# Other PSUM banks for the q/k products and the last tiles, the group norm's weight and bias on VectorE, and new instruction orders

### What is the reference?

```python
h = concat(token_table[ids], category_table[ids])            # 1024 x 256 per core
X = layernorm(h)
Q, K = xpos(X @ W_Q), xpos(X @ W_K, downscale=True)          # rotation with a growing / falling amplitude
V = X @ W_V
scores = (Q @ K.T) * D                                       # D[n, m] = gamma ** (n - m), 0 for m > n
Y = scores @ V
Yn = (Y - mean(Y)) / sqrt(var(Y) + 1e-5) * gn_weight + gn_bias   # mean and var over the 32 of a head
gate = X @ W_G; gate = gate * sigmoid(gate)
h = h + (gate * Yn) @ W_O
q_lhs, q_rhs = int8(layernorm(h)), int8(rhs)                 # rounded by each row's / column's largest value
h = h + (q_lhs @ q_rhs) * lhs_scale * rhs_scale
```

### Which lines change?

q/k products of tiles 1, 2, 4 and 5 go to the two banks of Y; the transposes of the quantised rows go to the q/k bank; the last three output products go to the score banks and one quantised product to the shared bank. The group norm's weight is multiplied in with the scale on VectorE and its bias added with the gate, each as two instructions per tile, and GpSimd's affine step falls away. The q/k weights come in one transfer, and the transfers of the V and gate weights and of the rotation tables wait for gathers. All orders but that of the stores are new; on GpSimd the first `rstd1` stands after the third gather, and the hand-placed table load `load_rsqrt` comes later on ScalarE. The core of the diff:

```diff
+QK_BANK = (0, 1, 2, 0, 1, 2, 0, 0)
+OUT_BANK = (-1, -1, -1, -1, -1, 0, 1, 2)
+ACC_BANK = (3, 3, 3, 3, 3, 3, -1, 3)
...
     "tensor": """
-        transpose_x 0  project_qk 0  project_qk_rest 0  project_v 0  transpose_x 1  project_qk 1  gate_product 0
-        project_qk_rest 1  project_v 1  gate_product 1  transpose_x 2  transpose_qk 0  project_qk 2  transpose_x 3
...
-        output 5  transpose_q 3  variance 7  transpose_q 4  ffn 3  output 6  transpose_q 5  ffn 4  output 7  ffn 5
-        transpose_q 6  ffn 6  transpose_q 7  ffn 7""",
+        transpose_x 0  project_qk 0  project_qk_rest 0  transpose_x 1  project_v 0  project_qk 1  project_qk_rest 1
+        gate_product 0  project_v 1  transpose_x 2  gate_product 1  project_qk 2  project_v 2  transpose_x 3
+        update 0  project_qk_rest 2  project_qk 3  gate_product 2  project_qk_rest 3  transpose_x 4  transpose_qk 0
+        project_v 3  project_qk 4  transpose_x 5  project_v 4  gate_product 3  transpose_qk 1  project_qk 5
...
+        transpose_qk 7  recall 6  retain 6  scores 7  variance 6  output 4  recall 7  retain 7  ffn 2  output 5
+        variance 7  transpose_q 3  output 6  transpose_q 4  ffn 3  output 7  transpose_q 5  ffn 4  transpose_q 6
+        ffn 5  transpose_q 7  ffn 6  ffn 7""",
     "vector": """
-        centre_v 0  stats1 0  aggregate1 0  split_qk 0  normalise1 0  stats1 1  aggregate1 1  split_low 0  split_v 0
...
+        split_qk 0  stats1 0  aggregate1 0  stats1 1  aggregate1 1  normalise1 0  centre_v 0  split_low 0
+        normalise1 1  split_v 0  stats1 2  stats1 3  aggregate1 2  aggregate1 3  split_low 1  rotate 0  stats1 4
+        shift1 2  split_low 2  stats1 5  aggregate1 4  rotate 1  aggregate1 5  stats1 6  split_low 3  shift1 3
...
+        residual 5  row_maximum 5  scale_y 7  row_scale 5  gate_y 7  residual 6  row_inverse 5  row_maximum 6
+        dequantise 3  row_scale 6  residual 7  row_inverse 6  row_maximum 7  row_scale 7  row_inverse 7  dequantise 4
+        dequantise 5  dequantise 6  dequantise 7  add_result 7""",
     "scalar": """
-        high_of_qk 0  high_of_v 0  high_of_g 0  split_high 0  split_high 1  copy_v 0  gate 0  normalise1 2
...
-        copy_qk 2  gate 7  load_rsqrt 0  copy_scores 0  copy_qk 3  copy_scores 1  copy_scores 2  square_y 0
...
+        copy_v 7  gate 7  copy_scores 0  copy_qk 2  copy_scores 1  square_y 0  copy_qk 3  rstd_y 0  copy_qk 4
+        square_y 1  copy_qk 5  rstd_y 1  copy_scores 2  copy_scores 3  quantise 0  copy_scores 4  square_y 2
+        square_y 3  rstd_y 2  sum_squares 0  copy_q 0  rstd_y 3  copy_scores 5  copy_qk 6  rstd2 0  sum_squares 1
+        quantise 1  load_rsqrt 0  rstd2 1  copy_scores 6  square_y 4  sum_squares 2  copy_q 1  square_y 5  rstd2 2
...
     "gpsimd": """
-        gather 0  gather 1  gather 2  gather 3  gather 4  gather 5  rstd1 0  split_gate 0  rstd1 1  gather 6
-        add_rotated 0  rstd1 2  gather 7  add_rotated 1  rstd1 3  add_rotated 2  rstd1 4  add_rotated 3
...
+        gather 0  gather 1  gather 2  rstd1 0  gather 3  rstd1 1  gather 4  split_gate 0  rstd1 2  gather 5  gather 6
+        add_rotated 0  gather 7  rstd1 3  double_mean 0  add_rotated 1  rstd1 4  add_rotated 2  add_rotated 3
+        mask_scores 0  add_rotated 4  add_rotated 5  mask_scores 1  double_mean 1  mask_scores 2  mask_scores 3
+        add_rotated 6  mask_scores 4  double_mean 2  double_mean 3  add_mean 0  add_mean 1  scale2 0  mask_scores 5
+        add_result 0  add_rotated 7  scale2 1  mask_scores 6  scale2 2  add_mean 2  add_mean 3  double_mean 4
+        add_result 1  mask_scores 7  scale2 3  add_result 2  add_mean 4  add_mean 5  scale2 4  add_mean 6  scale2 5
...
-        ps_out = bank_t[:, 0:D + 1]
...
-        ps_acc = bank_s[:, 3, D:]
-        ps_qt = ps_acc.rearrange("p (c n) -> p c n", n=P)
+        ps_row = bank_s[:, 3, D:]
+        ps_qt = bank_qk[:, 0:D].rearrange("p (c n) -> p c n", n=P)
+
+        def ps_qk(t):
+            return bank_qk[:, :] if QK_BANK[t] == 0 else bank_y[:, QK_BANK[t] - 1, :]
+
+        def ps_out(t):
+            return bank_t[:, 0:D + 1] if OUT_BANK[t] < 0 else bank_s[:, OUT_BANK[t], 0:D + 1]
+
+        def ps_acc(t):
+            return bank_t[:, 0:D] if ACC_BANK[t] < 0 else bank_s[:, ACC_BANK[t], D:]
...
             sp.dma_start(ids_sb[:, :], ids).then_inc(loaded_ids, 16)
+            sp.wait_ge(gathered[0], 16)
             sp.dma_start(wv_sb[:, :, :], w_v).then_inc(loaded_v, 16)
+            sp.wait_ge(gathered[1], 16)
+            load_rot(0)
             sp.dma_start(wg_sb[:, :, :], w_g).then_inc(loaded_g, 16)
-            sp.wait_ge(gathered[0], 16)
-            load_rot(0)
-            sp.wait_ge(gathered[1], 16)
+            sp.wait_ge(gathered[2], 16)
             load_rot(1)
             sp.wait_ge(gathered[4], 16)
...
-            def affine_y(t):
-                after(loaded_cols, 16)
-                after(yn_done, t + 1)
-                after(z_done, t - RING + 1)
-                for g in range(HG):
-                    half = slice(g * P, g * P + P)
-                    ins = nc.gpsimd.tensor_scalar(ya[:, t % RING, half], yn[:, t % RING, half], cols_sb[:, g:g + 1],
-                                                  cols_sb[:, HG + g:HG + g + 1], ALU.mult, ALU.add)
-                ins.then_inc(ya_done, 1)
...
             def scale_y(t):
+                after(loaded_cols, 16)
                 dve.wait_ge(y_rstd_done, t + 1)
-                after(ya_done, t - RING + 1)
-                nc.vector.tensor_tensor(yn[:, t % RING, :], ps_y(t), y_rstd[:, t % RING, :], ALU.mult)\
-                  .then_inc(yn_done, 1)
+                after(z_done, t - RING + 1)
+                for g in range(HG):
+                    half = slice(g * P, g * P + P)
+                    ins = nc.vector.scalar_tensor_tensor(yn[:, t % RING, half], ps_y(t)[:, half], cols_sb[:, g:g + 1],
+                                                         y_rstd[:, t % RING, half], ALU.mult, ALU.mult)
+                ins.then_inc(yn_done, 1)
 
             def gate_y(t):
-                dve.wait_ge(ya_done, t + 1)
+                dve.wait_ge(yn_done, t + 1)
                 after(gate_done, 2 * (t // 2) + 2)
                 after(out_done, t - RING + 1)
-                nc.vector.tensor_tensor(zT[:, t % RING, :, :], ya[:, t % RING, :].rearrange("p (g n) -> p g n", n=P),
-                                        gates[:, t // 2, :, t % 2, :], ALU.mult).then_inc(z_done, 1)
+                for g in range(HG):
+                    ins = nc.vector.scalar_tensor_tensor(zT[:, t % RING, g, :], yn[:, t % RING, g * P:g * P + P],
+                                                         cols_sb[:, HG + g:HG + g + 1], gates[:, t // 2, g, t % 2, :],
+                                                         ALU.add, ALU.mult)
+                ins.then_inc(z_done, 1)
...
+            def bank_of(name, t):
+                return {"project_qk": QK_BANK, "recall": (0, 1) * HPG, "output": OUT_BANK, "ffn": ACC_BANK}[name][t]
+
+            def bank_qk_read():
+                after(rotated, issued["project_qk@0"])
+                after(q_copied, issued["transpose_q"])
+
+            def bank_y_read(b):
+                after(rotated, issued["project_qk@1" if b == 0 else "project_qk@2"])
...
             def project_qk(t):
-                after(rotated, t)
+                if QK_BANK[t] == 0:
+                    bank_qk_read()
+                else:
+                    bank_y_read(QK_BANK[t] - 1)
+                    after(yn_done, issued["recall@0" if QK_BANK[t] == 1 else "recall@1"])
                 after(hi_done, t + 1)
                 after(high_qk, 1)
                 for k in range(KC):
-                    pe.matmul(bank_qk[:, :], xT_hi[:, t, k, :], wqk_hi[:, k, :], start=(k == 0), stop=False)
+                    pe.matmul(ps_qk(t), xT_hi[:, t, k, :], wqk_hi[:, k, :], start=(k == 0), stop=False)
...
             def output(t):
                 after(wo_centred, 1)
-                bank_t_read()
+                if OUT_BANK[t] < 0:
+                    bank_t_read()
+                else:
+                    bank_s_read(OUT_BANK[t])
                 pe.wait_ge(z_done, t + 1)
...
             def transpose_q(t):
-                bank_s_read(3)
+                bank_qk_read()
...
             def ffn(t):
                 after(rhs_fetched, 1)
-                bank_s_read(3)
+                if ACC_BANK[t] < 0:
+                    bank_t_read()
+                else:
+                    bank_s_read(ACC_BANK[t])
                 pe.wait_ge(q_copied, t + 1)
...
-            for half in (slice(0, D), slice(D, 2 * D)):
-                act.dma_start(wqk_sb[:, :, half], w_qk[:, :, half]).then_inc(loaded_qk, 16)
+            act.dma_start(wqk_sb[:, :, :], w_qk).then_inc(loaded_qk, 16)
```

(92 more changed lines are left out.)

53 lines of the change are left out of this document (6 added, 47 removed).

### Where does the old version spend its time?

The page is one execution under the profiler, slowest core; times in us unless marked ns, Lnnn a source line. Parts: engine busy times, 40 slices in busy tenths (PEclk is TensorE's granted clock), DMA queues, the critical chain, the costliest instruction groups (busy, mean ns, idle before and its releaser), DMA issues.

```text
span 88.7 us, 2149 instructions; the slowest of 8 cores (86.6 to 88.7 us)
## 1 busy us (share of the span) xinstructions
PE 72.4 (82%) x798; PEld 57.0 (64%) x798; DVE 51.8 (58%) x131; ACT 44.1 (50%) x110; POOL 50.9 (57%) x86
## 2 busy tenths in 40 slices
PE   4998003997999999999998997999899999766420
PEld 4997002776979899989665765776576667423100
DVE  0006926576747498971182056779775777979430
ACT  0500801002378456654974590759548786567310
POOL 4477896607690752000089474809968887494620
PEclk9999995559999999999999999999999999999975
DMA  0798593720027989300000000000001020101311
GB/s 2 116 236 290 86 301 152 199 68 0 0 65 199 298 163 319 141 8 0 0 7 0 7 4 0 7 0 4 7 0 59 0 67 0 59 0 59 118 59 59
DMA packets 4233, 7.01 MB, mean 79 GB/s; under 512 B 640, under 2 KB 2560, under 8 KB 4224
## 3 DMA queue, kind: packets, MB, share of 16 engines
q1 hardware_dynamic: 3296, 5.32, 21.8%
q0 software_dynamic: 384, 1.05, 4.2%
q10 hardware_dynamic: 544, 0.52, 2.2%
HBM read 5.84 MB, written 1.05 MB: 78 GB/s over the span
## 4 chain that ended last, share of the span: by engine, by line
PE 62%; POOL 12%; DVE 11%; issue 7%; ACT 2%; DMA 2%; DVEq 0%; POOLq 0%
POOL h L341 8%; PE bank_t L714 7%; PE bank_s L638 7%; PE bank_s L649 7%; PE bank_s L678 6%; PE bank_qk L620 5%; PE bank_qk L628 4%; PE bank_qk L623 4%; PE bank_y L700 4%; PE bank_y L689 3%; PE bank_t L657 3%; POOL ya L383 3%; PE bank_y L707 3%; PE bank_s L612 3%; DVE zT L535 2%
## 5 line engine op out<-in xcount | busy, mean ns | idle before, releaser
L367 POOL TENSOR_TENSOR qk_rot<-rot_cos,rot_sin 128x512 f32<-128x512 f32 x8 | 10.2, 1277 | 17.1 <-PE bank_t L667 10.4
L341 POOL DMA_INDIRECT h<-in_table,ids_sb x8 | 9.4, 1178 | 3.5 <-DMA ids_sb<-in_ids 1.8
L383 POOL TENSOR_SCALAR ya<-yn,cols_sb 128x128 f32<-128x128 f32 x16 | 7.1, 453 | 6.8 <-DVE yn L528 6.7
L714 PE MATMUL bank_t<-wo_sb,zT 128*128 128x257 f32 x32 | 8.8, 395 | 0.9 <-DVE zT L535 0.5
L792 ACT CAST xT_hi<-bank_s 128x256 fp32r<-128x256 f32 x8 | 3.0, 373 | 11.0 <-PE bank_s L612 10.9
L746 PE MATMUL bank_t<-zeros 128*128 128x128 f32 x40 | 7.4, 372 | 1.1 <-DVE zeros L571 1.1
L612 PE MATMUL bank_s<-ident,xhat 128*128 128x128 f32 x16 | 3.6, 310 | 5.7 <-DVE xhat L489 5.7
L503 DVE TENSOR_TENSOR rot_cos<-bank_qk,rot_sb 128x512 f32<-128x512 f32 x8 | 5.5, 690 | 4.6 <-PE bank_qk L628 2.9
L806 ACT COPY sT<-bank_s 128x768 f32<-128x768 f32 x8 | 6.4, 802 | 3.5 <-PE bank_s L678 3.4
L535 DVE TENSOR_TENSOR zT<-ya,gates 128x256 f32<-128x256 f32 x8 | 6.1, 764 | 3.1 <-POOL ya L383 3.1
L746 PEld LDWEIGHTS bank_t<-zeros 128*128 128x128 f32 x40 | 7.2, 284 | 1.1 <-DVE zeros L571 1.1
(11 more groups left out here) (93 smaller groups left out, 182.4 us busy)
## 6 DMA issues: line engine op xcount, KB each, us to landing
rot_sb<-in_rot_t SPq DMA_DIRECT2D x8, 384.0 KB, 6.7
out<-h SPq DMA_DIRECT2D x8, 128.0 KB, 1.7
wqk_sb<-in_w_qk ACTq DMA_DIRECT2D x2, 256.0 KB
wv_sb<-in_w_v SPq DMA_DIRECT2D x1, 256.0 KB
wg_sb<-in_w_g SPq DMA_DIRECT2D x1, 256.0 KB
wo_sb<-in_w_o SPq DMA_DIRECT2D x1, 256.0 KB, 4.3
rhs_sb<-in_rhs SPq DMA_DIRECT2D x1, 256.0 KB, 4.5
h<-in_table,ids_sb POOLq DMA_INDIRECT x8, 4.4
```

Source lines behind the costliest of these rows:

```text
L341: pool.indirect_dma_start(h0[:, t, 0:D], None, table, bass.IndirectOffsetOnAxis(ap=ids_sb[:, t:t + 1], axis=0))\
L367: nc.gpsimd.tensor_tensor(qk_rot[:, t % DEEP, :], rot_cos[:, t % RING, :], rot_sin[:, t % RING, :], ALU.add).then_inc(rot_added, 1)
L383: ins = nc.gpsimd.tensor_scalar(ya[:, t % RING, half], yn[:, t % RING, half], cols_sb[:, g:g + 1], cols_sb[:, HG + g:HG + g + 1], ALU.mult ...
L714: ins = pe.matmul(ps_out, zT[:, t % RING, k, :], wo_sb[:, k, :], start=(k == 0), stop=(k == KC - 1))
```

### How fast was the old version?

| what | us |
|---|---|
| time, median of 3 (lowest to highest) | 90.58 (90.47 to 90.86) |
| span of the profiled execution, slowest core | 88.7 |
| spans of the other cores | 86.6 to 88.4 |
| TensorE busy, of it | 72.4 |
| VectorE busy | 51.8 |
| GpSimd busy | 50.9 |
| ScalarE busy | 44.1 |

### Did it help?

New time over old: 0.969, so faster.

The kernel takes 87.7 us where it took 90.58 us: the ratio is 0.969 (95% interval 0.966 to 0.972), about 2.8 us less. (Two of the four executions, at 88.33 and 89.66 us, fell in a slower state that any kernel on all eight cores shows at times; all ratios here compare fast executions, of which this kernel had two, at 87.67 and 87.69 us.) The span of the slowest core falls from 88.7 to 85.9 us, but the cores, which lay within 2.1 us of one another, now lie 5.3 us apart.

The account below looks back on a forecast made before the run. Limits: TensorE waiting for the first tile, then TensorE busy, then a tile-by-tile end. Terms -2.2 - 0.3 + 0.5 - 0.5 - 1.6 + 0.4 = -3.7 us from 90.58 us gave 86.9 us, range 84.3 to 90.0 us.

Parts of the forecast that it names:

- the start: Until TensorE's first normalised tile: earlier first rstd saves 2.2 us, less low-clock time 0.3 us; second tile returns 0.5 us.
- the dense middle: TensorE's nearly gapless stretch from 20 to 72.5 us: the other PSUM banks remove few waits, worth 0.5 us.
- the end: From 72.5 us, one tile after another: shorter group-norm step in the last chain saves 1.6 us, less 0.4 us.
- a table load that moved: Table load moved into the busy middle: costs 0.4 us, set against the 1.6 us gained in the tail.
- the slower second tile: Early tiles: gather 3 and the gate weights come later, so the second tile may give back 0.5 us.
- fewer weights beside the first gathers: At the start: value weights no longer load beside the first gathers, so rstd 0 may start even before 9.8 us.
- The rival that was named for "slower": Late gathers and gate weights starve tiles 1 to 3, second low-clock stretch, table load holds pieces; 91.8 us, slower chance 0.10.
- The four half-width VectorE instructions: Group norm in the tail: 0.3 us each, 1.2 us together, replacing scale, affine and gate at about 2.4 us.

### Why was the prediction right, and which of its steps missed?

The forecast was 86.9 us with a range of 84.3 to 90.0 us; 87.7 us lies in it, and the direction was right. That the sum came so near is luck: two misses of opposite sign nearly cancel. For the start the forecast had 2.0 us of gain in all, and the slowest core lost 1.2 us; for the rest it had 1.7 us, and the slowest core gained 4.1 us.

**The main cause of the gain was missed, and its stage sized at less than half.** The gain comes from separate PSUM homes for the last tiles, used by an order made for them. The forecast gave the dense middle 0.5 us and the end 1.6 us, less 0.4 us for a table load that moved: 1.7 us. Measured, the stretch from the first tile's scores to the last dequantise went from 42.1 to 38.4 us on the median core. All of it lies after the last tile's scores, where 16.3 us became 12.2 us; the part before them did not gain the 0.5 us but grew by 0.4 us.

The forecast put the end down to the group norm, whose hop to GpSimd takes 0.89 us and stands twice in the chain of the end before. Taking the hop away is not taking the time away: with the group norm alone moved to VectorE the kernel took 89.1 us and the stretch was 1.3 us shorter, but only 0.3 us of that came behind the last scores, where the forecast had counted 1.6 us. The homes stood in the forecast's sum for the middle only, with nothing for the end. Before, the transposes of a tile's quantised rows and its quantised product shared one PSUM home, so that the last tiles went dequantise, transpose, copy, product, dequantise, one after the other. The chain of waits in the kernel before shows it:

```profile
81.45 0.49 DVE deq L563
...
81.99 0.45 PE bank_s L721 x2
...
82.46 0.39 ACT qT L848
...
82.99 0.39 PE bank_s L729 x2
...
83.50 0.49 DVE deq L563
...
84.05 0.45 PE bank_s L721 x2
```

The separate homes alone, in the old order, took 1.0 us from the end. In the new order, which sends outputs, transposes and products of the last tiles between one another, the homes carry much more: with the homes taken back and the order kept, the end was 3.3 us longer, the whole stretch 4.8 us, and the kernel took 92.9 us. The two parts by themselves sum to 1.3 + 1.0 = 2.3 us of the 3.7 us; the remaining 1.4 us belong to the new order together with the homes. The order was not run by itself, nor were group norm and homes together in the old order; against the group norm alone, the new order in the old homes made the stretch 2.3 us longer (40.8 and 43.2 us).

**The start was right up to TensorE's first transpose, and wrong behind it.** The step was: the first rstd no longer waits for six gathers, worth 2.2 us, and the slower second tile gives 0.5 us back. On the slowest core of each kernel the first transpose did come 1.9 us earlier (at 14.25 and at 12.39 us), on the median core 3.3 us, and a kernel that had only the early rstd of the change brought it from 14.0 to 12.1 us on the median core. But on the slowest core the first scores came 1.2 us later than before (43.06 and 44.28 us), so the whole gain at the front, and more, was given back. The term that failed is the price of the moved transfers, in two parts:

- The q/k weights in one transfer of 4 KB rows held up the 4 KB of token indices: GpSimd waited for them 5.1 us on the slowest core and 3.2 to 3.6 us on the others, and 1.8 to 2.2 us in the kernel before, which had two transfers. The forecast counted only fewer weights beside the first gathers. With nothing put back but the two transfers, the first gather started at 3.3 to 3.5 us on all cores instead of 4.9 to 6.9 us, the slowest first scores came at 41.4 us, and the kernel took 84.66 us. That is 1.7 us earlier at the scores than before the change, near the 2.0 us of the forecast. This one part of the change costs about 3 us, as much as the whole change brought. The Trainium skill's page "DMA: Bandwidth & Descriptors", section "Queues, rings and completion order", says that an engine turns between queues only at the end of a packet and may take some 9 to 17 descriptors in one go. Its direction agrees with the two traces, 144 packets against 544 and 5.1 against 1.7 us; how many descriptors went in one go here, no run shows, nor whether the shorter rows helped or the second half that was issued 0.66 us after the indices.
- Gate weights and later gathers come late. On GpSimd of the slowest core, the sixth gather stands behind the split of the gate weights, which waits 3.0 us:

```profile
17.97 1.28 POOL L356 TENSOR_TENSOR wg_lo<-wg_sb,wg_hi 128x512 fp32r<-128x512 f32 x1 [3.01 <-ACT wg_hi L805]
...
20.51 1.03 POOL L350 DMA_INDIRECT h<-in_table,ids_sb  x1 [0.18 <-issue]
```

It was issued at 10.2 us before. The fourth rotation table is issued only after the last gather has landed, VectorE waits for it, and TensorE behind VectorE:

```profile
33.64 0.69 DVE L502 TENSOR_TENSOR rot_cos<-bank_qk,rot_sb 128x512 f32<-128x512 f32 x1 [2.67 <-DMA rot_sb<-in_rot_t]
...
35.31 0.44 PE L632 MATMUL bank_s<-ident,xhat 128*128 128x128 f32 x2 [2.14 <-DVE xT_lo L493]
...
36.28 0.63 PE L673 MATMUL bank_s<-xT_hi,wg_hi 128*128 128x256 f32 x2
...
39.24 0.40 PE L673 MATMUL bank_s<-xT_hi,wg_lo 128*128 128x256 f32 x2
```

**The rival that was named for "slower" came, on some cores.** It said that late gathers and gate weights starve the early tiles and bring a second stretch at the low clock. After the 2.1 us stall above, the mean granted clock was 0.56 for 3.7 us, most of it at the lower of the two levels, 1.2 instead of 2.4 GHz, and a pair of gate products took 0.63 instead of 0.40 us. The slowest core and one other showed such a second stretch (mean clocks 0.927 and 0.925), six did not. It struck at the seventh tile's transpose on the slowest core and at the eighth on the other, not at the tiles that the forecast named, and didn't outweigh the end. Issuing that one table earlier took VectorE's wait on the slowest core and every second stretch away but brought no gain clear of noise (86.84 us, ratio 0.964 with an interval of 0.958 to 0.969, against 0.966 to 0.972); its slowest core was the one with the latest indices. With the q/k weights in two transfers and the table where the change puts it, no core showed a second stretch either.

**Two estimates held.** The four half-width VectorE instructions were put at 0.3 us each; alone they take 0.34 us, and a pair that overlaps takes 0.61 us, so that the step takes about 1.2 us for a tile as forecast. And VectorE's total stayed, 51.8 us before and 51.9 us after, although it runs four instructions a tile for the group norm where it ran two. One thing that may pay for it is the gate step. Before, it took 415 to 1484 ns at one shape:

```profile
L535 DVE TENSOR_TENSOR zT<-ya,gates x8: 415/680/1484, 52.5 to 78.5; 128x256 f32<-128x256 f32 x8
```

Two of them stand in the timeline of GpSimd and VectorE like this:

```profile
60.64 1.26 POOL L367 TENSOR_TENSOR qk_rot<-rot_cos,rot_sin 128x512 f32<-128x512 f32 x1
60.70 1.48 DVE L535 TENSOR_TENSOR zT<-ya,gates 128x256 f32<-128x256 f32 x1
...
75.05 0.72 POOL L401 TENSOR_TENSOR h<-deq,h 128x256 f32<-128x256 f32 x1
75.12 0.94 DVE L535 TENSOR_TENSOR zT<-ya,gates 128x256 f32<-128x256 f32 x1 [0.56 <-POOL ya L383]
```

Four of the eight took 0.93 to 1.48 us. Each of these began less than 0.1 us after a GpSimd instruction, the one that GpSimd started when its affine step had released the gate step, and ended 0.27 to 0.29 us after it; the other four took 0.41 to 0.43 us. The other seven cores show the same four long ones, with the same lag. After, the gate step no longer waits for GpSimd, and of its eight pairs one took 1.05 us, one 0.82 us and six 0.60 or 0.61 us.

The Trainium skill's page "SBUF — State Buffer", section "SBUF: two separate sides", says that a VectorE instruction with both inputs in SBUF and a GpSimd instruction that reads SBUF exclude each other; the spread in this row and the lag agree.

The table load that moved was not tried alone. The trace after has three loads of 1.28 us where there were two, at 1.2, 49.7 and 64.5 us on the slowest core; what the third costs stays open.

### What carries over to other kernels?

At the end of a kernel the number of PSUM homes, and an order that uses them, decide how many tiles are in flight: look for transposes and products that wait for VectorE's read of the tile before, and give the last tiles homes that earlier stages have left free; change homes and order together, for the homes alone brought 1.0 us here, and the order without them cost.

Look at the first small transfer that everything waits for (indices, here), and at what large rows are issued beside it. A saved DMA instruction cost 3 us here. An instruction that is gone from the last chain does not shorten it by its own length, as what stood beside it may now be the limit: two hops of 0.89 us brought 0.3 us at the end. On many cores, read the slowest one: up to the first scores the median core had gained 1.1 us where the slowest had lost 1.2 us.

### What did the runs show of the hardware that was not expected?

One transfer of 512 KB in 4 KB rows beside a 4 KB transfer on another queue made GpSimd wait 3.2 to 5.1 us for the small one on the eight cores; with the same bytes in two transfers of 1 KB rows the wait was 1.6 to 1.7 us. The two other kernels that were run with the one transfer show 2.6 to 4.9 us, the four with two transfers 1.6 to 2.2 us. The cores also lay further apart with it: spans of 80.6 to 85.9 us with one transfer, 79.7 to 83.1 us with two.

A stall of 2.1 us in the middle of dense work was followed by 3.7 us at a mean granted clock of 0.56, so that by an estimate from these two figures the clock alone took another 3.7 x (1 - 0.56) = 1.6 us, and the stall cost nearly twice its length. A stall of 1.5 us at the same tile on another core of the same execution was not followed by such a stretch.

In the kernel before, a VectorE instruction with both inputs in SBUF (the gate step) that began less than 0.1 us after a long GpSimd instruction ended 0.27 to 0.29 us after that one ended, 32 times of 32 on the eight cores. It took 0.93 to 1.49 us, where it took 0.41 to 0.43 us otherwise.
